# A decoder block on one core: an earlier copy on ScalarE and a fill moved to the prologue on GpSimd

## The edit

On ScalarE, in group 3 of a step, the copy of attn_oT now stands ahead of hi_self. As hi_self is there for n = 0 and 1 alone, and the copy from n = 1 on, this reorders one pair of instructions, in step 1. On GpSimd the two fills of fresh_rows go from the end of step 1 to the prologue, between the first and the second inverse_std.

```diff
@@ ScalarE, group 3 @@
                     if g == 3:
-                        if n + LEAD_PREP < NB:
-                            hi_self(n + LEAD_PREP)
                         if 0 <= n - 2 < NB:
                             hi_cross(n - 2)
                         if 1 <= n <= NA:
                             act.wait_ge(oT_ready, n)
                             if n >= 2:
                                 act.wait_ge(proj_ready, n - 1)
                             act.activation(attn_oT[:], bank_m[:, 0:P], ACT.Copy).then_inc(oT_taken, 1)
+                        if n + LEAD_PREP < NB:
+                            hi_self(n + LEAD_PREP)
@@ GpSimd, prologue @@
             inverse_std(norm_groups[0], 1)
+            pool.memset(fresh_rows[:].bitcast(U32), 0).then_inc(fresh_zero, 1)
+            pool.wait_ge(fresh_zero, 1)
+            pool.memset(fresh_rows[0:1, :].bitcast(U32), ONES).then_inc(fresh_one, 1)
             inverse_std(norm_groups[1], 2)
@@ GpSimd, steps @@
-                    if (n, g) == (1, 3):
-                        pool.memset(fresh_rows[:].bitcast(U32), 0).then_inc(fresh_zero, 1)
-                        pool.wait_ge(fresh_zero, 1)
-                        pool.memset(fresh_rows[0:1, :].bitcast(U32), ONES).then_inc(fresh_one, 1)
```

## The program it belongs to

```python
x = x + attn(layernorm(x), w_qkv, w_proj, b_proj)              # rope, softmax over 128 keys
x = x + xattn(layernorm(x), ctx, ctx, mask, Wq, Wk, Wv, Wo)    # causal and padding mask
x = x + ffn(layernorm(x), w_gate, w1, w3, w2)                  # 8 experts of 256, top 2
```

## Where the time went without the edit

| | |
|---|---|
| median of 3 runs | 213.56 us (213.18 to 213.57) |
| profiled execution | 213.04 us, its span 211.3 us |
| mean granted clock | 0.984 |
| TensorE matmul busy | 195.9 us (93%) |
| VectorE busy | 148.5 us (70%) |
| ScalarE busy | 108.9 us (52%) |
| GpSimd busy | 91.3 us (43%) |

### One profiled run, no edit

The page is one execution under the profiler, slowest core; times in us unless marked ns, Lnnn a source line. Parts: engine busy times, 40 slices in busy tenths (PEclk is TensorE's granted clock), DMA queues, the critical chain, the costliest instruction groups (busy, mean ns, idle before and its releaser), DMA issues.

```text
span 211.3 us, 5141 instructions
## 1 busy us (share of the span) xinstructions
PE 195.9 (93%) x1836; PEld 148.0 (70%) x1836; DVE 148.5 (70%) x442; ACT 108.9 (52%) x232; POOL 91.3 (43%) x144
## 2 busy tenths in 40 slices
PE   6798779959999999999999989999999999999993
PEld 2497446646676766776566556688888888888883
DVE  7787778657877877888888777676566556555554
ACT  8575636566677676676566746422328222222220
POOL 7354252682122222667555674554334443334300
PEclk9999999999999999999999975999999999999999
DMA  4836687464565466764533490000000001000001
GB/s 122 236 76 143 160 197 162 99 143 82 140 139 115 113 123 129 155 136 109 126 86 111 144 293 3 2 0 5 0 0 3 0 0 50 3 0 0 0 3 50
DMA packets 32834, 18.27 MB, mean 86 GB/s; under 512 B 22738, under 2 KB 31130, under 8 KB 32810
## 3 DMA queue, kind: packets, MB, share of 16 engines
q1 hardware_dynamic: 32810, 17.95, 36.1%
HBM read 11.35 MB, written 5.77 MB: 81 GB/s over the span
## 4 chain that ended last, share of the span: by engine, by line
PE 61%; DVE 11%; POOL 3%; issue 3%; ACT 1%; DVEq 0%; ACTq 0%
PE bank_r L498 14%; PE bank_r L456 6%; PE bank_b L436 4%; PE bank_a L419 4%; PE bank_b L484 4%; PE bank_b L486 4%; PE bank_b L485 4%; PE bank_a L485 3%; PE bank_a L484 3%; PE bank_a L486 3%; PE bank_m L575 3%; DVE neg_max L804 3%; PE bank_m L548 2%; PE bank_a L423 2%; PE bank_n L594 2%
## 5 line engine op out<-in xcount | busy, mean ns | idle before, releaser
L804 DVE TENSOR_REDUCE neg_max<-bank_a 128x4 f32<-128x512 f32 x64 | 42.8, 677 | 3.5 <-PE bank_a L419 3.4
L734 ACT ACTIVATE probs<-bank_b 128x512 f32<-128x512 f32 x64 | 37.8, 599 | 9.2 <-PE bank_b L436 9.2
L498 PEld LDWEIGHTS bank_r<-w_sb,hid 128*128 128x128 f32 x256 | 30.7, 192 | 1.2
L498 PE MATMUL bank_r<-w_sb,hid 128*128 128x128 f32 x256 | 31.1, 275 | 0.0
L678 ACT ACTIVATE silu_sb<-bank_a 128x512 f32<-128x512 f32 x16 | 9.6, 598 | 35.3 <-PE bank_a L486 35.3
L419 PE MATMUL bank_a<-k_rows,q_rows 96*128 96x128 bf16 x256 | 24.7, 221 | 2.2 <-DMA k_rows<-scratch 1.4
L456 PE MATMUL bank_r<-probs,v_aug 128*9 128x128 f32 x512 | 26.6, 281 | 0.0
L1120 POOL TENSOR_SCALAR_AFFINE_SELECT probs<-probs 128x512 f32<-128x512 f32 x32 | 20.5, 651 | 12.2 <-ACT probs L734 12.0
L436 PE MATMUL bank_b<-q_rows,k_rows 96*128 96x128 bf16 x256 | 25.5, 223 | 0.0
L419 PEld LDWEIGHTS bank_a<-k_rows,q_rows 96*128 96x128 bf16 x256 | 16.3, 98 | 9.1 <-issue 3.0
L436 PEld LDWEIGHTS bank_b<-q_rows,k_rows 96*128 96x128 bf16 x256 | 19.1, 100 | 4.7 <-issue 0.6
(11 more groups left out here) (142 smaller groups left out, 392.2 us busy)
## 6 DMA issues: line engine op xcount, KB each, us to landing
q_rows<-scratch SPq DMA_DIRECT2D x16, 192.0 KB, 3.7
k_rows<-scratch SPq DMA_DIRECT2D x16, 192.0 KB, 3.9
w_sb<-in_L_ffn_w_dram SPq DMA_DIRECT2D x12, 256.0 KB, 3.4
scratch<-parts SPq DMA_DIRECT2D x8, 320.0 KB, 3.6
scratch<-parts_x SPq DMA_DIRECT2D x8, 320.0 KB, 3.6
q_rows<-fresh_rows SPq DMA_DIRECT2D x8, 72.0 KB
ctx_sb<-in_ctx_dram SPq DMA_DIRECT2D x1, 512.0 KB, 4.4
res<-in_x_dram SPq DMA_DIRECT2D x1, 256.0 KB, 3.8
```

The lines of the kernel that those rows point to most:

```text
L498: mm = pe.matmul(bank_r[k % 2][:, bb * P:(bb + 1) * P], hid[:, k % 2, c, bb * P:(bb + 1) * P], w2_sb[:, k % NE, c, :], start=(c == 0), sto ...
L734: act.activation(probs[:, u % PR, :], bank_b[u % 2][:, :], ACT.Exp, scale=SCALE)\
L804: dve.tensor_reduce(neg_max[:, n % 2, g * GH:(g + 1) * GH], bank_a[u % 2][:, :].rearrange("p (h k) -> p h k", h=GH), AX.X, ALU.max, negate ...
```

## On the chip

| | before | after |
|---|---|---|
| median | 213.56 us (213.18 to 213.69, 4 runs) | 210.38 us (209.74 to 211.53, 4 runs) |
| profiled execution, its span | 213.04, 211.3 us | 211.53, 209.8 us |
| mean granted clock of the profiled execution | 0.984 | 0.984 |
| TensorE, VectorE, ScalarE, GpSimd busy | 195.9, 148.5, 108.9, 91.3 us | 196.4, 149.0, 108.9, 91.3 us |

A forecast was written before the change was run, and what follows sets the result against it. The prediction took TensorE to bound the seam of steps 1 and 2 only in part, as it waited on the chain rstd, xn, transpose. Gains of 0.57 + 1.1 = 1.7 us less 0.3 gave 1.4 us: 212.2 us, range 211.4 to 213.1.

The forecast's parts named there:

- both mechanisms: Seam of steps 1 and 2: copy first brings statistics 0.57 us sooner; without fills, GpSimd's rstd starts about 1.1 us sooner.
- the sum: Whole kernel: 1.7 us gained at the seam less 0.3 us in the prologue, 1.4 us faster.
- The gain of the chain: Steps 1 and 2, rstd, xn, transpose: statistics 0.57 us sooner plus rstd about 1.1 us sooner, together 1.7 us.
- The edits work in series: Steps 1 and 2, theory for the copy alone: fills still hold xn's transpose, time within 0.4 us of before.
- The price in the prologue: Prologue: second rstd about 0.2 us late and first xn slowed beside a fill; 0.3 us charged, all on the path.
- The strongest way to the other side: Prologue slips 0.9 us behind a whole fill, DMA waits grow, next exp's wait swallows the gain: 213.9 us; slower, chance 0.06.

## Afterwards

### Why the prediction was wrong

The forecast was 212.2 us in a range of 211.4 to 213.1, and 210.38 was measured. The direction and both mechanisms were right; the sum lacked a term and mis-sized two.

**The missing term: TensorE's clock.** The prediction summed by how much the chain behind TensorE's two waits in step 2 (1.27 and 1.23 us) gets shorter, and took the rest of the kernel as fixed. But behind such waits the granted clock fell from 2.4 to 1.2 GHz in some executions. Matmuls without use that fill a wait show what this costs. With only the later wait of step 14 (1.23 us, the same in both kernels) filled, the kernel before still fell to the lower level from 46 to 52.7 us in its trace and lost 1.9 us there, and its runs lay between 211.74 and 214.02 us. With all three waits filled its median was 211.9 us. The kernel before thus carries some 213.56 - 211.9 = 1.7 us of clock in its median. The changed kernel has no idle stretch of that size left in step 2, and its clock stayed at 1.00 there in all three traces that have both edits. What it still loses, 210.38 - 209.73 = 0.65 us, goes with the wait of step 14: with that filled it took 209.73 us with 0.13 us between four runs. Not all scatter is the clock, though: with the fills late and that wait filled, two runs with a full clock took 210.04 and 210.53 us. The clock's part in the change is therefore some 1.0 to 1.2 us. The medians are of 4 to 10 runs, and this part is as uncertain as they are. Why the same wait brings the clock down in one execution and not in the next was not tried. The Trainium skill, "TensorE: Matmul & The Clock Gate", Part 1, says that the window of the monitor behind the gate is free-running and does not reset when a kernel starts; the traces agree in so far as two executions with the same instructions up to step 14 differ, one with a fall at 46 us and one with none.

**The gain of the chain, 0.57 + 1.1 = 1.7 us, measured 2.1.** From the transpose of attn_o in step 1 to that of xn in step 2 it took 6.63 us before and 4.54 after, and at a full clock the two kernels stand 2.0 to 2.2 us apart. The shorter chain is the main cause of the result, some two thirds of the 3.18 us between the medians. The step of the sum that failed here is that it ended at the start of rstd, GpSimd's part of the normalisation, and not at the end of xn, VectorE's part behind it. The residual came 0.65 us sooner, counted from the transpose of attn_o (0.57 forecast), the fills stood in the way for 1.1 us more as forecast, and xn itself then took 0.35 us and not 0.69, because it no longer ran beside GpSimd's next operation: with only the fills moved it took 0.35 us as well. The prediction had read that 0.69 us and charged it only on the price side.

**The edits work in series, as the prediction had it.** Moving the copy alone left the interval at 6.63 us and the time at 213.36 us against 213.65, a ratio of 0.9979 (0.9944 to 1.0014): the projection came early and xn waited for the fills all the same. With the fills moved alone xn was ready 1.43 us sooner, and the copy adds 0.67 us to that; that kernel's time, 213.73 us against 213.65, shows no gain, for TensorE still waited 1.28 us for attn_oT and the clock fell behind that.

**The price in the prologue, 0.3 us, did not show.** The prediction charged 0.3 us because the fills would hold up the second rstd and slow the first xn. The trace shows more than that, for the first xn waited out a whole fill (0.94 against 0.35 us) and the next ones started 0.57 us later than before. Yet with the fills moved on to the end of GpSimd's prologue, and the wait of step 14 filled, the kernel took 209.93 us (209.74 to 210.53), against 209.73 on another chip with the fills where the change puts them. In its trace VectorE waited 0.59 us for the input in place of the fill. In four of the five traces without the fill VectorE waited for that load, and the profiled execution of before is the fifth. The error was to take a row of one execution, in which that load had landed early, as the path of all.

The three together make up the miss: about 1.0 us of clock, 0.4 us of chain and 0.3 us of price are 1.7 of the 1.8 us between the forecast gain of 1.4 us and the 3.18 measured.

**The strongest way to the other side** was that the first xn waits out a whole fill, the prologue slips, and the wait for the next exp swallows the gain. The first of these came, the last did not: TensorE waited 0.36 us for the maxima of the scores (neg_max_h) and went on, and the 1.5 us between the two profiled spans held from step 2 to the end.

### What to carry to other kernels

A wait of TensorE can cost more than its length, since the clock may fall behind it: look at the granted clock behind each idle stretch, and compare times only at equal clock. Matmuls put into the waits, which left the chain as it was here (6.64 us against 6.63), part the two, and they also quieted the scatter of the runs: 0.13 us for the changed kernel and 0.84 us for the kernel before, in place of 1.8 and some 4.8 us. Where one wait depends on two engines in turn, moving the earlier one's work alone gave nothing: the chain still took 6.63 us, until the later one's work was moved as well.

### What the runs showed of the hardware

- A VectorE TENSOR_SCALAR of 128x128 float32 that started 0.08 us behind a GpSimd MEMSET took 0.94 us and not 0.35, and ended 0.08 us behind it. The one beside a GpSimd TENSOR_TENSOR of 0.66 us took 0.69 us and ended 0.09 us behind it. In the changed kernel a VectorE COPY of 128x256 bf16 behind a longer GpSimd operation took 1.18 us and not 0.22 and ended 0.09 us behind it; TensorE lost nothing by it, being 1.59 us ahead of the kernel before at the transpose of step 2 and 1.60 us at the next projection. The Trainium skill, "SBUF — State Buffer", section "SBUF: two separate sides", says that VectorE and GpSimd share a port pair as an exclusive lock: of a GpSimd operation and a VectorE operation of certain kinds, the one that starts first has it for the whole instruction. These three ends agree.
- A fill of one partition took GpSimd 0.94 us, as long as one of 18 partitions and about as long as one of 96 (0.95), with 1024 words per partition in all three: the number of partitions made no difference.
- Behind idle stretches of 1.2 to 2.2 us the clock fell in some executions, for 3.4 to 6.8 us. Two of these falls were measured: 1.4 us lost in a fall of 3.4 us, and 1.9 us in one of 6.8. A lower clock in the last 2 us, when TensorE had done its work, did not show in the time: an execution of the changed kernel with the late fills, and step 14 filled, had a mean of 0.65 in that stretch and took 209.74 us, the shortest of its four. The mean clock of a run alone thus doesn't tell what was lost.
